# The second layer's projection and summaries between the first feed-forward's two groups, its weight rounding half a triple further ahead

## The edit

The loops over the two groups are written out. Between the groups TensorE now turns the next group's first two sequences, makes the projection, turns the first group's result back, turns the other two sequences and makes the summaries; `u` and `all8` become buffers that outlive the stage, and the banks they use are free at that place. VectorE takes the largest values of half `n + 1` and rounds half `n` in step `n` (before: half `f`, and half `f - 1`). In the recurrence stage the summary matmuls have four banks instead of two; the first two stand ahead of the triples' turns, the next two behind triples 0 and 1, and the last four behind triples 6, 8, 10 and 12.

```diff
             def _(pe):
-                with pe.Fori(0, B // GB) as g:
...
+                def project():
+                    pe.wait_ge(u_ready, 1)
+                    for fb in range(KC):
+                        for kc in range(KC):
+                            mm = nc.tensor.matmul(b_u[0][:, fb * B:(fb + 1) * B], early.win[:, kc, fb * P:(fb + 1) * P],
+                                                  k.ctx_sum[:, kc, :], start=(kc == 0), stop=(kc == KC - 1))
+                    mm.then_inc(projected, 1)
+
+                def summaries():
+                    pe.wait_ge(u_made, KC)
+                    for kc in range(KC):
+                        mm = nc.tensor.matmul(b_u[1][0:B, :], early.u[:, kc, :], early.wout[:, kc, :],
+                                              start=(kc == 0), stop=(kc == KC - 1))
+                    mm.then_inc(all_made, 1)
+
+                for b in range(GB):
+                    turn_x(b)
+                for n in range(FC):
+                    gate_up(n)
+                    if n > 0:
+                        down_part(n - 1)
+                down_part(FC - 1)
+                turn_x(GB)
+                turn_x(GB + 1)
+                project()
+                turn_y(0)
+                turn_x(GB + 2)
+                turn_x(GB + 3)
+                summaries()
+                gate_up(FC)
+                pe.wait_ge(all_copied, 1)
+                for n in range(FC + 1, 2 * FC):
+                    gate_up(n)
+                    down_part(n - 1)
+                down_part(2 * FC - 1)
+                turn_y(1)
...
             def _(act):
...
+                copy_y(0)
+                copy_x(GB)
+                copy_x(GB + 1)
+                act.wait_ge(u_ready, 1)
+                act.wait_ge(projected, 1)
+                for fb in range(KC):
+                    act.activation(early.u[:, fb, :], b_u[0][:, fb * B:(fb + 1) * B], ACT.Identity, bias=early.binT[:, fb:fb + 1]) \
+                        .then_inc(u_made, 1)
+                copy_x(GB + 2)
+                copy_x(GB + 3)
+                act.wait_ge(all_made, 1)
+                act.copy(early.all8[:], b_u[1][0:B, :]).then_inc(all_copied, 1)
...
             def _(dve):
...
-                    for f in range(FC):
...
-                        scales(f)
-                        if f >= 1:
-                            rounding(f - 1)
-                    rounding(FC - 1)
-                    for j in range(GB):
...
+                scales(0)
+                for n in range(2 * FC):
+                    product(n)
+                    if n == FC - 1:
+                        normalize(GB)
+                        normalize(GB + 1)
+                    if n + 1 < 2 * FC:
+                        scales(n + 1)
+                    rounding(n)
+                    if n == 3:
+                        dve.wait_ge(early_in, 6 * 16)
+                        dve.tensor_scalar(early.binT[:], early.binT[:], k.weight_sum[:, 0:1], None, ALU.mult).then_inc(u_ready, 1)
+                    if n == FC - 1:
+                        normalize(GB + 2)
+                        normalize(GB + 3)
+                    if n % FC == FC - 1:
+                        for b in range(n // FC * GB, n // FC * GB + GB):
+                            add(b)
...
-        g_bank, t_bank = k.bank[2:4], k.bank[4:8]
+        g_bank, t_bank = k.bank[0:4], k.bank[4:8]
...
                 def summary(i):
 
-                    if i == 0:
-                        pe.wait_ge(each_made, 1)
-                        pe.wait_ge(all_copied, 1)
-                    if i >= 2:
-                        pe.wait_ge(got_read, i - 1)
-                    nc.tensor.matmul(g_bank[i % 2][0:S, :], each[:, ORDER[i], :], all8[:], start=True, stop=True).then_inc(got, 1)
-
-                summaries()
+                    if i >= 4:
+                        pe.wait_ge(got_read, i - 3)
+                    nc.tensor.matmul(g_bank[i % 4][0:S, :], each[:, ORDER[i], :], all8[:], start=True, stop=True).then_inc(got, 1)
+
+                pe.wait_ge(each_made, 1)
+                for i in range(2):
+                    summary(i)
                 for t in range(FC):
                     turn(t)
-                    if t < B:
-                        summary(t)
+                    if t < 2:
+                        summary(t + 2)
+                    elif t >= 6 and t % 2 == 0 and t // 2 + 1 < B:
+                        summary(t // 2 + 1)
```

More of the change, by code:

```diff
@@ L24 @@
 LN_EPS = 1e-5
-AHEAD = 2
 ROUND = 1.5 * 2.0 ** 23
@@ L2549, in stage_columns_ffn @@
         early_in, triples_in = sem("early_in"), sem("triples_in")
+        u_ready, projected, u_made = sem("u_ready"), sem("projected"), sem("u_made")
+        all_made, all_copied = sem("all_made"), sem("all_copied")
         def loads(sp):
@@ L2563, in store @@
                 def store(t, i):
-                    sp.wait_ge(rounded_made, AHEAD + t * 4 + 2 * i + 2)
+                    sp.wait_ge(rounded_made, t * 4 + 2 * i + 2)
                     sp.dma_start(one(rounded, t * 2 + i), tri[i][:]).then_inc(tri_out[i], 16)
@@ L2580, in _ @@
             def _(pe):
-                with pe.Fori(0, B // GB) as g:
-                    for j in range(GB):
-                        pe.wait_ge(xn_made, g * GB + j + 1)
-                        pe.wait_ge(xT_made, g * GB + j + 1)
-                        for kc in range(KC):
[L2587 to L2602, removed]
-                        if f >= 1:
[L2604 to L2609, removed]
@@ new lines, in turn_x, with gate_up @@
+                def turn_x(b):
+                    j = b % GB
+                    pe.wait_ge(xn_made, b + 1)
+                    if j >= 2:
+                        pe.wait_ge(xT_made, b - 1)
+                    for kc in range(KC):
+                        mm = nc.tensor.transpose(b_g[j % 2][:, kc * S:(kc + 1) * S], xn[j % 2][:, kc * P:(kc + 1) * P],
+                                                 k.ident[0:S, 0:S])
+                    mm.then_inc(x_turned, 1)
+                def gate_up(n):
+                    f = n % FC
+                    if f == 0:
+                        pe.wait_ge(xT_made, (n // FC + 1) * GB)
+                    if n >= 2:
+                        pe.wait_ge(h_made, n - 1)
+                    for w, banks in ((gate, b_g), (up, b_u)):
+                        for kc in range(KC):
+                            mm = nc.tensor.matmul(banks[f % 2][:, 0:GT], w[:, kc, f * P:(f + 1) * P], xT[:, kc, :],
+                                                  start=(kc == 0), stop=(kc == KC - 1))
+                    mm.then_inc(gu_made, 1)
@@ new lines, in down_part, with turn_y @@
+                def down_part(n):
+                    f = n % FC
+                    if f == 0 and n > 0:
+                        pe.wait_ge(added, n // FC * GB)
+                    pe.wait_ge(h_made, n + 1)
+                    for d in range(KC):
+                        mm = nc.tensor.matmul(b_y[d][:, 0:GT], down[:, f, d * P:(d + 1) * P], h[f % 2][:],
+                                              start=(f == 0), stop=(f == FC - 1))
+                    mm.then_inc(h_used, 1)
+                def turn_y(g):
+                    pe.wait_ge(yT_made, (g + 1) * KC)
@@ L2615, in _, with copy_x @@
+                for n in range(FC + 1, 2 * FC):
[3 more added lines that the diff above has]
+                turn_y(1)
             @block.scalar
             def _(act):
[L2617 to L2622, removed]
-                    for f in range(FC):
[L2624 to L2628, removed]
+                def copy_x(b):
+                    j = b % GB
+                    act.wait_ge(x_turned, b + 1)
+                    act.copy(xT[:, :, j * S:(j + 1) * S], b_g[j % 2][:, 0:KC * S].rearrange("p (c s) -> p c s", c=KC)) \
+                        .then_inc(xT_made, 1)
@@ L2629, in _, with silu, copy_y @@
+                def silu(n):
+                    act.wait_ge(gu_made, n + 1)
+                    if n >= 2:
+                        act.wait_ge(h_made, n - 1)
+                    act.activation(sg[n % 2][:], b_g[n % 2][:, 0:GT], ACT.Silu).then_inc(silued, 1)
+                def copy_y(g):
+                    act.wait_ge(h_used, (g + 1) * FC)
                     for d in range(KC):
                         act.copy(yT[:, d, :], b_y[d][:, 0:GT]).then_inc(yT_made, 1)
+                for b in range(GB):
+                    copy_x(b)
@@ new lines, in _ @@
+                for n in range(FC):
+                    silu(n)
+                copy_y(0)
[8 more added lines that the diff above has]
+                copy_x(GB + 3)
@@ L2632, in _ @@
+                act.wait_ge(all_made, 1)
+                act.copy(early.all8[:], b_u[1][0:B, :]).then_inc(all_copied, 1)
+                for n in range(FC, 2 * FC):
+                    silu(n)
+                copy_y(1)
             @block.vector
             def _(dve):
[L2634 to L2638, removed]
@@ L2639, in _ @@
```

(100 more changed lines are left out.)

## What the kernel has to compute

```python
# layer 1's feed-forward; its weights are interpolated earlier
inter = silu(einsum('bsh,ih->bsi', h, gate_w)) * einsum('bsh,ih->bsi', h, up_w)
y = einsum('bsi,hi->bsh', inter, down_w)

# layer 2's first part (kv is the context, Z the normalized rows)
x = einsum('btd,ed->bte', kv, W_in) + b_in
s = sigmoid(decay) * s + x_t                      # scan over t
summary = mean(einsum('btd,ed->bte', states, W_out) + b_out, axis=1)   # one row per sequence
y = Z + summary
out = (y - mu) / sqrt(var + 1e-5) * gamma + beta

# layer 2's feed-forward: each weight is rounded in blocks of 32 along its last axis
q = (blocks / scales).astype(float8_e4m3fn) * scales
```

## Baseline

| | before |
|---|---|
| time, median of 3 | 2543.6 us |
| profiled execution, its own time | 2543.85 us |
| its span | 2542.1 us |
| PE busy | 2374.4 us (93%) |
| DVE busy | 1359.9 us (53%) |
| ACT busy | 777.8 us (31%) |
| POOL busy | 729.6 us (29%) |
| mean granted TensorE clock | 0.957 of full |

### One profiled run, no edit

One profiled execution on the slowest core, in us unless ns is written; L12 is line 12 of the kernel. 1 busy time (PEld: TensorE's weight loads), 2 busy tenths in 40 slices (PEclk: granted clock), 3 DMA queues, 4 the chain that ended last, 5 costly groups with the idle time before them and its releaser, 6 DMA issues. The chain is left out here.

```text
span 2542.1 us, 30522 instructions
## 1 busy us (share of the span) xinstructions
PE 2374.4 (93%) x10329; PEld 1279.7 (50%) x10329; DVE 1359.9 (53%) x3458; ACT 777.8 (31%) x2049; POOL 729.6 (29%) x721
## 2 busy tenths in 40 slices
PE   8999999989999999999789999779998899998799
PEld 4455555555455654555465555434444344444354
DVE  5544343125111415777467757676664355555897
ACT  1144444213011124555440110221110255654333
POOL 3655454105000004221123323310000255656200
PEclk9999999989999999999859999889999899999799
DMA  6026100033365532110152212440000321210100
GB/s 189 1 78 244 57 17 8 1 106 104 149 236 196 195 116 69 55 40 17 39 181 75 99 74 104 153 170 6 5 9 7 108 56 46 61 41 25 35 13 14
DMA packets 93674, 203.25 MB, mean 80 GB/s; under 512 B 18580, under 2 KB 37428, under 8 KB 91864
## 3 DMA queue, kind: packets, MB, share of 16 engines
q1 hardware_dynamic: 87384, 188.26, 22.1%
q0 software_dynamic: 6144, 13.13, 1.9%
HBM read 150.45 MB, written 45.94 MB: 77 GB/s over the span
## 5 line engine op out<-in xcount | busy, mean ns | idle before, releaser
L3559 POOL TENSOR_SCALAR a_p<-a_p,a_li 100x257 f32<-100x257 f32 x252 | 188.3, 766 | 118.3 <-DVE a_li L3416 118.3
L672 POOL TENSOR_SCALAR a_shared<-a_shared,a_li 128x361 f32<-128x361 f32 x104 | 131.5, 1265 | 180.7 <-DVE a_li L580 180.7
L2597 PE MATMUL bank<-f_xT,s_w 128*128 128x400 f32 x512 | 181.4, 509 | 1.3 <-ACT f_xT L2621 1.3
L3162 PE MATMUL bank<-l_early,a_ctx 128*128 128x512 f32 (+1 forms) x384 | 180.3, 615 | 0.0
L2177 PE MATMUL bank<-s_wgu,f_xT 128*128 128x512 f32 x384 | 168.9, 593 | 0.7 <-ACTq L2384 0.7
L2597 PEld LDWEIGHTS bank<-f_xT,s_w 128*128 128x128 f32 x512 | 99.2, 194 | 78.3 <-issue 6.2
L1892 POOL DMA_INDIRECT a_got<-slots_y,slots_of x32 | 33.9, 1058 | 322.8 <-POOLq L1232 314.0
L2177 PEld LDWEIGHTS bank<-s_wgu,f_xT 128*128 128x128 f32 x384 | 72.7, 190 | 92.2 <-issue 90.5
L3162 PEld LDWEIGHTS bank<-l_early,a_ctx 128*128 128x128 f32 (+1 forms) x384 | 68.9, 189 | 84.9 <-issue 84.9
L352 PE MATMUL bank<-a_wk,a_ctx 128*128 128x512 f32 (+1 forms) x192 | 94.5, 613 | 9.1 <-DMA a_wk<-in_L_xattn_Wk 5.8
L730 ACT ACTIVATE a_shared<-a_shared,a_nm 128x361 f32<-128x361 f32 x104 | 62.1, 597 | 98.9 <-DVE a_nm L574 98.9
(11 more groups left out here) (453 smaller groups left out, 4907.1 us busy)
## 6 DMA issues: line engine op xcount, KB each, us to landing
slots_x<-zero SPq DMA_DIRECT2D x4, 4096.0 KB, 26.9
f_triple<-in_L_ffn_triples SPq DMA_DIRECT2D x16, 768.0 KB, 4.1
rounded<-f_triple SPq DMA_DIRECT2D x16, 768.0 KB, 3.3
s_whole<-in_L_ffn_w SPq DMA_DIRECT2D x24, 512.0 KB, 3.8
e_wg<-in_L_ffn_w_gate SPq DMA_DIRECT2D x16, 704.0 KB, 4.4
e_wu<-in_L_ffn_w_up SPq DMA_DIRECT2D x16, 704.0 KB, 6.1
e_wd<-in_L_ffn_w_down SPq DMA_DIRECT2D x16, 512.0 KB, 4.1
e_xg<-slots_x SPq DMA_DIRECT2D x16, 512.0 KB, 5.3
```

The costliest lines, as they stand in the source:

```text
L672: pool.tensor_scalar(p[s % NP], p[s % NP], li[:, b % 2, h:h + 1], None, ALU.mult).then_inc(normed, 1)
L2597: mm = nc.tensor.matmul(banks[f % 2][:, 0:GT], w[:, kc, f * P:(f + 1) * P], xT[:, kc, :], start=(kc == 0), stop=(kc == KC - 1))
L3162: mm = nc.tensor.matmul(bank[0:m, :], columns[:, kc], w[:, kc, :], start=(kc == 0), stop=(kc == KC - 1))
L3559: pool.tensor_scalar(p[g % 2][j][:, lo:hi], p[g % 2][j][:, lo:hi], li[:, h, i:i + 1], None, ALU.mult) \
```

## Measured

The kernel now needs 0.99% less time.

The changed kernel takes 2516.96 us (median of 4, 2516.62 to 2521.32) against 2543.6 us before: a ratio of 0.9901 with a 95% interval of 0.9885 to 0.9916, 26.6 us faster. The forecast was 2517 us.

The account below looks back on a forecast made before the run. Three stretches on the path, each bound by something else, were to save 4 us between the groups, 5 at the second group's end and 17.3 in the recurrence stage: 26.3 us, so 2517 us, between 2510 and 2526.

Parts of the forecast that it names:

- 4 us between the groups: Between the groups: TensorE's idle gap filled with independent work gives 1.5 us, plus 2.7 if the clock stays up.
- 5 us at the end of the second group: End of the second group: last rounding half a step earlier, GpSimd's last store source earlier, residual adds end the stage; 5 us.
- 17.3 us in the recurrence stage: Recurrence stage: 12.8 us from VectorE no longer idling for the first summary, 4.5 from ending sooner behind VectorE.
- The three mechanisms: Gap filled between the groups, rounding earlier at the second group's end, recurrence stage freed of its waits: 4, 5, 17.3 us.
- 12.8 and 4.5 us: Recurrence stage: VectorE's 12.84 us idle for the first summary goes; end behind VectorE shrinks from 7.5 to about 3 us.
- 14 triples take 43 us at 3.05 us each: Recurrence stage: triples, bound by the transfers, take about 43 us, just as long as VectorE's steps.
- the last half triple ready 5.5 us earlier: End of the second group: GpSimd's last store source, before ready at 1609.5 us, comes about 5.5 us earlier.
- The 2.7 us for the clock: Second group's start: 26 gate matmuls each save 105 ns if the clock stays up, 2.7 us.
- 12.2 us of TensorE work: Between the groups: x turns, projection, y turns and summaries estimated at 12.2 us in place of the 13.7 us stretch.
- the x turns: Between the groups: they no longer wait for the residual; estimated 3.2 us.
- The way to slower: Buffers stored and refilled inside two steps: 14 late refills holding TensorE 2.5 us each lose 35 us, 2552 us; slower chance 0.02.
- 1.3 us of slack: Triple buffers: about 1.3 us to spare when a buffer must be stored and refilled inside two steps.

## Review

### Why the prediction was right

The forecast was 2517 us, as the sum of 4 us between the groups, 5 us at the end of the second group and 17.3 us in the recurrence stage. The measured time is 2516.96 us, and in the profiles the three parts gave 6.3, 5.6 and 17.2 us. The three mechanisms were right; that the total came out to a tenth of a microsecond is luck. The parts measured in the profiles add up to 29.1 us where the forecast had 26.3 and the medians differ by 26.6, and single runs of the kernel before lay up to 10.9 us apart.

**Main cause: two waits taken out of the recurrence stage, 17.2 of the 29.7 us by which the changed part is shorter in the profiles.** The stage went from 65.1 to 48.0 us. VectorE's eight steps set its length before and after; from the first use of a summary to the last residual they took 41.2 and 41.9 us. Two things moved around them. The first summary was there 3.5 us behind the start of the stage instead of 16.4, because the projection and the summaries had been made between the groups. And the next stage began 2.5 us behind VectorE instead of 7.5, because the loads of the weight triples no longer waited for turns that waited for VectorE, so SyncE could copy the finished rows out while VectorE worked. In the kernel before, TensorE waited for VectorE at four of the summary matmuls between the turns, 8.5 us in all, and the row copies came last; here the last of these waits and the copies:

```profile
1656.55 1.72 PE L2966 MATMUL bank<-l_summaries,l_each 8*100 8x512 f32 x2 [2.91 <-DVE l_added L2889]
...
1666.73 11.50 SPq L2036 DMA_DIRECT2D s_rows<-res  x14
```

After the change TensorE waits for VectorE only once in this stage, at its start (2.83 us), and the copies begin at 1637.4 us, 14.2 us ahead of VectorE's end.

Each of the two was tested by itself: with the summary matmuls back behind the turns and in two banks the stage took 53.9 us, with the projection back in the stage 57.1 us, and in the kernel before, which has both, 65.1 us. Against the kernel before that is 11.2 us for the moved projection without the freed triples and 8.1 us the other way round; together they gave 17.2. The two overlap, because 3.1 of the 8.1 us are not the freed triples' doing: they are an earlier first summary, most of it because the projection met a clock that had not yet fallen (4.60 us instead of 7.00); TensorE had stood idle for 2.45 us ahead of it instead of 8.08. The other 5.0 are the freed triples (2.5 instead of 7.5 us behind VectorE). The forecast had these terms as 12.8 and 4.5 us; measured were 12.9 and 5.0 us, less 0.7 us by which the steps grew.

**The transfers were not in the way, and faster than taken.** The forecast let 14 triples take 43 us at 3.05 us each, just as long as the steps. The last one was turned 37.2 us behind the stage's start (1606.2 to 1643.4), so they came every 2.6 us or so. This term was mis-sized, without consequence, as it lay under VectorE's 45 us.

**End of the second group: 5 us forecast, 5.6 measured.** The claim was that the rounding, half a step earlier, lets the last store go out earlier and leaves the residual adds to end the stage. With the rounding alone put back the stretch took 11.5 us instead of 5.9, with the loops written out as in the changed kernel. The forecast had the last half triple ready 5.5 us earlier. Counted from the last down matmul it is 6.7 us earlier (0.4 us behind it instead of 7.1), which is of no consequence, as the adds end the stage. The forecast did not name that the adds end 3.4 us earlier too (4.9 instead of 8.3 us behind the last down matmul): ahead of them VectorE now does one rounding, where it did the largest values and two roundings. Its adds in the kernel before:

```profile
1607.86 2.85 DVE L2683 TENSOR_TENSOR res<-res,bank 100x512 f32 x4
```

**Between the groups: 4 us forecast, 6.3 measured in the profile, 3.6 in the stretch and 2.7 in the second group.** The 2.7 us for the clock came out exactly (132.0 to 129.2 us). It does not even need a clock that stays up: in four profiles in which the clock fell between the groups the second group took 129.2 us as well, as it was back up before the gate matmuls. The stretch itself was forecast as 12.2 us of TensorE work and took 10.1: the term that was too large is the x turns, priced at the slow clock (1.6 us for 8) although they now run at full clock (0.85 us for 8). But 10.1 us is the good case. In two other profiles the clock fell to half during the projection and the stretch took 13.4 us: with the rounding put back, and with the summary matmuls put back behind the triples' turns, where the code up to that place is the very same. So the clock's state there was luck, and a gain of 0.3 to 3.6 us is what this stretch can claim. With the old order between the groups it took 21.6 us and the kernel 2526.94 us, which shows that the order of the work is what pays there.

The Trainium skill, in "TensorE: Matmul & The Clock Gate", section "What's actually happening", says that the slow clock is the default and that activity releases it, and that the same kernel can spend differing numbers of matmuls at it from run to run. The second half agrees with the trace: the same instructions ran at a granted clock of 1.00 in one profile and of 0.50 in another (2.4 and 1.2 GHz).

**The way to slower did not come.** The forecast saw only 1.3 us of slack for a buffer that is now stored and refilled inside two steps. It was right that the slack is small: between the first gate matmul and the end of the stage VectorE waits four times for a refill, and for GpSimd's last half six times, where before it had none of these waits. About half of that comes with the rounding moved ahead (with it put back alone 5.1 us are left of 9.9), the rest with the other parts. The waits of the kernel after (us in total, times, longest):

```profile
DVE f_top L2724 <- POOL f_triple L2770: 6.2, 6, 1.4
DVE res L2739 <- PE bank L2619: 4.0, 2, 3.6
DVE f_top L2724 <- DMA f_triple<-in_L_ffn_triples: 3.7, 4, 1.8
```

VectorE took it out of its own idle time; the second group took 129.2 us with these waits and 129.2 us with the rounding put back and half of them.

**What was left out.** 1.1 us between the start of the stage and the first gate matmul (13.2 to 12.2 us), which all seven kernels with the written-out loops show and which was in no term. It is hardly a gain: the first gate matmuls run at a granted clock of 0.50 in every profile, and the first 32 took 13.1 to 14.1 us instead of 12.7. From the start of the stage to the first group's last down matmul it is 144.1 us before and 143.5 to 144.5 us in the seven others.

### What to carry to other kernels

Work that depends on nothing near it belongs where the engine that does it waits anyway: here 7.3 us of small matmuls went into a stretch of 13.7 us that even got shorter, and the engine that had waited 12.8 us for them started at once. When one queue issues both loads for a later stage and copies that depend on another engine, look at what the loads themselves wait for: freeing them here gave 5.0 us though the transfers were never the longest chain. Divide a profile at fixed events before comparing totals: the single runs of one kernel lay up to 10.9 us apart (2536.89 to 2547.75 us), while two stretches of equal code repeated within 0.1 us (129.23 to 129.24 us for the second group in seven profiles, 47.96 to 48.00 us for the same recurrence stage in five). Not every stretch does: where the clock changes in it, equal code took 10.1 or 13.4 us, and the part ahead of the stage took 1307.8 to 1317.5 us, so one profile does not settle a difference of 3 us there.

### What the runs showed of the hardware

TensorE's granted clock can fall to half while the engine's rows show no idle time at all. During 32 matmuls of 8 columns it fell in two of three profiles and cost 3.3 us (13.4 instead of 10.1); with 64 of them it fell about 2.6 us behind the first one and stayed down until the first of the summaries, 20.2 us for the stretch. With matmuls of 128 columns in place of the 32 (3.76 us instead of 3.66) it stayed at 1.00, in the one profile there is. That it was the narrow matmuls that brought it down is not shown. The Trainium skill, in "TensorE: Matmul & The Clock Gate", section "HAM oscillation — how this bites in real kernels", describes falls of the clock behind waits that leave the engine idle. The kernel before the change shows that case as well: no matmul from 1460.5 to 1466.4 us, and a granted clock of 0.50 from 1467 to 1475 us. Its rows there are the first turn of the next group and one stretch of 2 us (window, its length, busy time and matmuls, granted clock, share of the transfer engines, GB/s):

```profile
1466.40 1.59 PE L2587 MATMUL bank<-ident,f_xn 100*128 100x100 f32 x8 [5.95 <-DVE f_xn L2669]
...
1467.00:1469.00 2.00, 1.78 (x11) 0.50 0.33 77
```

A small matmul's cost is also not its columns: 8 columns took 114 ns each and 128 columns 118 ns (3.66 and 3.76 us for 32) at full clock.
